# Mixture-of-experts tail of a two-layer block: spread weights, gates and ups taken two blocks at a time, instruction lists ordered anew

**Trace summary.** The page is one execution under the profiler, slowest core; times in us unless marked ns, Lnnn a source line. Parts: engine busy times, 40 slices in busy tenths (PEclk is TensorE's granted clock), DMA queues, the critical chain, the costliest instruction groups (busy, mean ns, idle before and its releaser), DMA issues.

```text
span 155.8 us, 4679 instructions; the slowest of 8 cores (152.1 to 155.8 us)
## 1 busy us (share of the span) xinstructions
PE 146.6 (94%) x1531; PEld 121.6 (78%) x1531; DVE 103.0 (66%) x297; ACT 80.5 (52%) x281; POOL 42.1 (27%) x57
## 2 busy tenths in 40 slices
PE   5969899999999999999999788999999999999992
PEld 1336789998999999788899555776775798998982
DVE  1345799965842547848426578897669987856682
ACT  3013754768794377876531237850646833286220
POOL 1020322228250244502800730831711031100000
PEclk9986999999999999999999999999999999999999
DMA  3999995000000000000000792000000000000000
GB/s 65 201 282 365 330 337 187 2 4 0 0 4 0 4 2 2 6 0 0 4 4 0 243 268 85 6 0 4 0 4 2 0 0 0 4 0 2 6 34 34
DMA packets 3815, 9.71 MB, mean 62 GB/s; under 512 B 720, under 2 KB 1360, under 8 KB 3536
## 3 DMA queue, kind: packets, MB, share of 16 engines
q1 hardware_dynamic: 3792, 9.41, 20.1%
HBM read 9.15 MB, written 0.26 MB: 60 GB/s over the span
## 4 chain that ended last, share of the span: by engine, by line
PE 80%; DVE 7%; issue 4%; DMA 3%; ACT 2%; POOL 1%; DVEq 0%; ACTq 0%; POOLq 0%
PE bank L401 9%; PE bank L346 8%; PE bank L817 8%; PE bank L335 8%; PE bank L1418 6%; PE bank L429 5%; PE bank L415 5%; PE bank L444 5%; DMA kv<-in_kv 3%; PE bank L1483 3%; PE bank L928 3%; PE bank L1273 3%; PE bank L948 2%; PE bank L1262 2%; PE bank L1112 2%
## 5 line engine op out<-in xcount | busy, mean ns | idle before, releaser
L487 ACT ACTIVATE pc_exp<-bank,pc_neg_max 128x128 f32<-128x128 f32 x64 | 22.6, 372 | 7.2 <-DVE pc_neg_max L605 7.2
L649 POOL TENSOR_TENSOR pc_probs<-pc_exp,pc_exp_rsum 128x512 f32<-128x512 f32 x16 | 16.6, 1040 | 34.8 <-DVE pc_exp_rsum L612 23.8
L817 PE MATMUL bank<-zero 128*128 128x512 bf16 x64 | 18.6, 415 | 0.0
L401 PE MATMUL bank<-pc_kvT,pc_q 128*128 128x128 f32 x128 | 16.6, 275 | 0.5 <-DVE pc_q L522 0.5
L522 DVE COPY pc_v<-bank 128x512 f32<-128x512 f32 x16 | 11.0, 685 | 8.2 <-PE bank L346 8.2
L401 PEld LDWEIGHTS bank<-pc_kvT,pc_q 128*128 128x128 f32 x128 | 15.6, 192 | 0.8 <-issue 0.7
L487 ACT ACTIVATION_READ_ACCUMULATOR pc_exp<-bank,pc_neg_max 128x1 f32 x64 | 13.6, 212 | 0.0
L605 DVE TENSOR_REDUCE pc_neg_max<-bank 128x4 f32<-128x512 f32 x16 | 11.0, 685 | 3.1 <-PE bank L401 2.8
L1428 ACT ACTIVATE mg_silu<-bank 128x256 f32<-128x256 f32 x18 | 6.7, 384 | 11.8 <-PE bank L1418 8.4
L498 ACT ACTIVATE pc_probsT<-bank 128x512 f32<-128x512 f32 x16 | 9.5, 602 | 5.4 <-PE bank L415 5.3
L817 PEld LDWEIGHTS bank<-zero 128*128 128x128 bf16 x64 | 6.5, 105 | 6.6 <-issue 2.7
(11 more groups left out here) (195 smaller groups left out, 364.8 us busy)
## 6 DMA issues: line engine op xcount, KB each, us to landing
w<-in_w SPq DMA_DIRECT2D x2, 1024.0 KB, 12.9
wqk<-in_wqk SPq DMA_DIRECT2D x4, 384.0 KB, 8.5
wg<-in_wg SPq DMA_DIRECT2D x1, 576.0 KB, 5.2
wu<-in_wu SPq DMA_DIRECT2D x1, 576.0 KB, 7.7
wd<-in_wd SPq DMA_DIRECT2D x1, 576.0 KB, 7.6
kv<-in_kv SPq DMA_DIRECT2D x2, 256.0 KB, 7.6
wv<-in_wv SPq DMA_DIRECT2D x1, 512.0 KB, 10.0
wout<-in_wout SPq DMA_DIRECT2D x1, 512.0 KB, 10.4
```

Source lines behind the costliest of these rows:

```text
L401: mm = pe.matmul(bank[c % 2][:, k * P:(k + 1) * P], self.q[:, b, h:h + 2, :], self.kvT[:, b, :], start=True, stop=True)
L487: e = act.activation(self.ex[i][:, k, :], bank[i][:, k * P:(k + 1) * P], ACT.Exp, bias=self.nmax[i][:, k:k + 1], scale=-1.0, accum_out=sel ...
L649: pool.tensor_tensor(self.pn[n % 2][:], self.ex[n % 2][:], self.rz[n % 2][:].unsqueeze(2).to_broadcast((P, 4, P)), ALU.mult).then_inc(self ...
L817: pe.matmul(self.bank[:], zero[:, 0:P], zero[:], start=True, stop=True)
```

**Old kernel.**

- median of three runs: 155.84 us (155.56 to 156.79)
- profiled execution: 157.31 us, span 155.8 us on its slowest core (the others 152.1 to 154.1)
- busy, share of the span: PE 146.6 us (94%), DVE 103.0 us (66%), ACT 80.5 us (52%), POOL 42.1 us (27%)
- busy in 135 to 140 us: PE 5.00, DVE 3.21, ACT 3.65
- busy in 145 to 150 us: PE 5.00, DVE 3.27, ACT 1.41
- granted clock from 115 us on: 1.00
- chain that ended last, by engine: PE 80%, DVE 7%, issue 4%, DMA 3%, ACT 2%

**Task.**

```python
def _L1_ffn_ref(x, Wr, Wg, Wu, Wd, Sg, Su, Sd):
    shared = silu(xf @ Sg) * (xf @ Su) @ Sd
    probs = softmax(xf @ Wr, axis=-1)
    topk_p, topk_i = top_k(probs, 2)                       # of 16 experts of 64 columns each
    cw = zeros((T, 16)).at[arange(T)[:, None], topk_i].add(topk_p)
    routed = sum over experts e: (silu(xf @ Wg[e]) * (xf @ Wu[e])) @ Wd[e] * cw[:, e]
    return routed + shared
```

**Change tried.** Both halves: the spread weights of two blocks go side by side into one bank of 512 columns (two products, one semaphore step), and VectorE multiplies them with the two blocks' products in one instruction of 512 columns; their downs follow as a pair. Second half only: the gates of two blocks go into one bank and the ups into another, so that one silu and one product serve two blocks; block 0 stays alone. The second half then has two pairs of banks, (3, 6) and (0, 1), in place of four single banks. All four lists of steps are new, and `tb:5`, a one-column exponential that has ScalarE load its table, moves from shortly before the second router's softmax into the first stage.

```diff
-            gu.append(GateUp(G, 1, later, mw, (3, 6, 0, 1), gu[0], room[1]))
+            gu.append(GateUp(G, 1, later, mw, ((3, 6), (0, 1)), gu[0], room[1]))
 class GateUp:
+        self.wide = 2 if before else 1
+    def turn(self, m):
+        return (m + self.wide - 1) // self.wide
+    def filled(self, m):
+        return m % self.wide == 0
+    def places(self, m):
+        if self.wide == 1:
+            bank = self.G.bank[self.banks[m % len(self.banks)]]
+            return bank[:, 0:HT * P], bank[:, HT * P:2 * HT * P]
+        at = HT * P * ((m + 1) % 2) if m else 0
+        return [self.G.bank[b][:, at:at + HT * P] for b in self.banks[self.turn(m) % 2]]
...
     def tensor(self, pe, k):
-            if m == 2 and self.before:
+            if m == 1 and self.before:
                 pe.wait_ge(*self.before.s_pr.at(BLOCKS))
-            if m >= len(self.banks):
-                pe.wait_ge(*self.s_pr.at(m + 1 - len(self.banks)))
+            if self.turn(m) >= depth:
+                pe.wait_ge(*self.s_pr.at(self.turn(m) + 1 - depth))
...
     def vector(self, dve, k):
-        if at == 2:
-            dve.wait_ge(*self.s_si.at(m + 1))
+        if at == 2 and self.filled(m):
+            turn, (_, up, prod) = self.turn(m), self.whole(m)
+            dve.wait_ge(*self.s_si.at(turn + 1))
+            dve.tensor_tensor(prod, up, self.silu[turn % 2][:, 0:prod.shape[1]], ALU.mult).then_inc(self.s_pr.sem, 1)
 class Mixture:
+    def spread(self, pe, q):
...
+        for i in range(2):
+            mm = pe.matmul(self.G.bank[self.spreads[q % len(self.spreads)]][:, i * HT * P:(i + 1) * HT * P],
+                           self.mw.sel[:, (2 * q + i) * P:(2 * q + i + 1) * P], self.cwT[:], start=True, stop=True)
+        mm.then_inc(self.s_c.sem, 1)
     def vector(self, dve, k):
+            dve.tensor_tensor(self.hid[q % 2][:], G.bank[self.spreads[q % len(self.spreads)]][:], self.gu.pairs[q],
+                              ALU.mult).then_inc(self.s_hd.sem, 1)
 ORDER "tensor", from the end of the first half's scores:
-        "ao0:14 as1:9 ao0:16 idle4:14 ao1:0 mx0:0 idle4:6 mx0:2 ao1:4 idle4:1 mg0:0 idle4:2 mg0:3 idle4:1 ao1:6 "
-        "ao1:8 ao1:12 mx0:10 mx0:9 mg0:6 mg0:9 mx0:11 ao1:10 ao1:14 mg0:12 mx0:13 ao1:16 mg0:15 mg0:18 mx0:16 "
-        "mx0:14 mx0:17 mg0:21 mx0:19 mg0:24 mx1:0 mx0:22 mx0:20 mx0:23 mx1:2 mx0:25:26 mg1:0 mg1:3 mx0:29 mg1:6 "
-        "mx0:28 mg1:9 mx1:9 mg1:12 mx0:31 mg1:15 mx0:32 mx1:11 mx0:35 mx1:10 mx1:13:14 mx1:17 mg1:18 mx1:16 "
-        "mx1:20 mg1:21 mx1:19 mx1:22:23 mg1:24 mx1:26 mx1:25 mx1:28:29 mx1:32 mx1:35 "
+        "as1:2 as1:24 ao0:10 ao0:14 as1:9 ao0:16 idle4:17 ao1:0 mx0:0 idle4:3 ao1:4 mx0:2 mg0:0 ao1:6 ao1:8 "
+        "ao1:12 mg0:3 ao1:10 idle4:1 mx0:10 mg0:6 mg0:9 mx0:9 ao1:14 mx0:11 mg0:12 ao1:16 mx0:16 mg0:15 mg0:18 "
+        "mx0:17 mx0:23 mx1:0 mx0:22 mg0:21 mg0:24 mg1:0 mx1:2 mx0:28 mg1:3 mg1:6 mg1:9 mx0:29 mg1:12 mx0:35 "
+        "mx1:10 mx1:9 mg1:15 mg1:18 mx1:11 mg1:21 mg1:24 mx1:16 mx1:22 mx1:17 mx1:23 mx1:29 mx1:35 mx1:28 "
 ORDER "scalar", end:
-        "as1:11 mx0:1 as1:16 as1:21 mx0:5 mg0:1 mg0:4 mx0:10 mg0:7 mg0:10 ao1:15 mg0:13 mg0:16 mg0:19 mg0:22 "
-        "mx1:1 mg0:25 tb:5 mx1:5 mg1:1 mg1:4 mg1:7 mx1:10 mg1:10 mg1:13 mg1:16 mg1:19 mg1:22 mg1:25 "
+        "mw:5 as1:11 mx0:1 as1:16 as1:21 mx0:5 mg0:1 mg0:4 ao1:15 mg0:7 mx0:10 mg0:10 mg0:13 mg0:16 mg0:19 mx1:1 "
+        "mg0:22 mg0:25 mg1:1 mx1:5 mg1:7 mg1:13 mx1:10 mg1:19 mg1:25 "
 ORDER "vector", end:
-        "mg0:23 mg0:26 mx0:27 mx1:6:8 mg1:2 mg1:5 mx0:30 mx0:33 mg1:8 mg1:11 mx1:12 mx1:15 mg1:14 mx1:18 mx1:21 "
-        "mx0:36 mg1:17 mx1:24 mg1:20 mx1:27 mg1:23 mg1:26 mx1:30 mx1:33 mx1:36 "
+        "mg0:8 ao1:15 mx0:15 mg0:11 mg0:14 ao1:16 ao1:18 mx0:21 mg0:17 ao1:17 mg0:20 mx1:3 mx0:27 mg0:23 mg0:26 "
+        "mx1:4 mg1:2 mx0:33 mx1:6:8 mg1:8 mg1:14 mx0:36 mx1:15 mx1:21 mg1:20 mg1:26 mx1:27 mx1:33 mx1:36 "
```

More of the change, by code:

```diff
@@ L33 @@
 BLOCKS = E1 * F1 // P + 1
+PAIRS = (BLOCKS - 1) // 2
 BIG_HI = float(3814 << 18)
@@ L1376, in pieces @@
 def pieces(*tiles):
-    flat = [x[:].rearrange(form) for x, form in tiles]
-    return [x[:, i * HT * P:(i + 1) * HT * P] for x in flat for i in range(2)]
+    return [x[:].rearrange(form) for x, form in tiles]
 class GateUp:
@@ L1388, in __init__ @@
         self.G, self.mw, self.banks, self.before = G, mw, banks, before
+        self.wide = 2 if before else 1
+        turns = 1 + (BLOCKS - 1) // self.wide
         def sb(name, shape, dt=F32):
@@ L1396, in __init__, with whole, prod @@
         self.zh, self.zl = sb("zT_hi", [P, HT * P], FR), sb("zT_lo", [P, HT * P], FR)
-        self.silu = [sb(f"silu{i}", [P, HT * P]) for i in range(2)]
-        self.prod = (room + [sb(f"prod{i}", [P, HT * P])[:] for i in range(BLOCKS - len(room))])[:BLOCKS]
+        self.silu = [sb(f"silu{i}", [P, self.wide * HT * P]) for i in range(2)]
+        self.pairs = room[:(BLOCKS - 1) // 2]
+        self.first = room[-1][:, 0:HT * P] if len(room) > len(self.pairs) else sb("prod0", [P, HT * P])[:]
         self.s_zh, self.s_zl = sem("s_zh"), sem("s_zl")
         self.s_gu = sem("s_gu", BLOCKS)
-        self.s_si, self.s_pr = sem("s_si", BLOCKS), sem("s_pr", BLOCKS)
+        self.s_si, self.s_pr = (Signal(G.sem(f"mg{half}_{n}"), 0, turns) for n in ("s_si", "s_pr"))
+    def turn(self, m):
[8 more added lines that the diff above has]
+        return [self.G.bank[b][:, at:at + HT * P] for b in self.banks[self.turn(m) % 2]]
+    def whole(self, m):
+        if self.wide == 1 or m == 0:
+            return (*self.places(m), self.prod(m))
+        return (*(self.G.bank[b][:] for b in self.banks[self.turn(m) % 2]), self.pairs[self.turn(m) - 1])
+    def prod(self, m):
+        return self.pairs[(m - 1) // 2][:, (m - 1) % 2 * HT * P:((m - 1) % 2 + 1) * HT * P] if m else self.first
     def tensor(self, pe, k):
@@ L1405, in tensor @@
         if at == 0:
-            bank, mw = self.G.bank[self.banks[m % len(self.banks)]], self.mw
+            mw, depth = self.mw, len(self.banks)
             if m % mw.PIECE == 0:
@@ L1410, in tensor @@
                 pe.wait_ge(*self.s_zl.at(1))
-            if m == 2 and self.before:
+            if m == 1 and self.before:
                 pe.wait_ge(*self.before.s_pr.at(BLOCKS))
-            if m >= len(self.banks):
-                pe.wait_ge(*self.s_pr.at(m + 1 - len(self.banks)))
+            if self.turn(m) >= depth:
+                pe.wait_ge(*self.s_pr.at(self.turn(m) + 1 - depth))
             cols = slice(m * P, (m + 1) * P)
-            for i, name in enumerate(("wg", "wu")):
+            for name, place in zip(("wg", "wu"), self.places(m)):
                 for n, (w, z) in enumerate(((mw.high, self.zh), (mw.low, self.zh), (mw.high, self.zl))):
-                    mm = pe.matmul(bank[:, i * HT * P:(i + 1) * HT * P], w[name][:, cols], z[:], start=(n == 0),
-                                   stop=(n == 2))
+                    mm = pe.matmul(place, w[name][:, cols], z[:], start=(n == 0), stop=(n == 2))
             mm.then_inc(self.s_gu.sem, 1)
@@ L1423, in scalar @@
         m, at = divmod(k, 3)
-        if at == 1:
+        if at == 1 and self.filled(m):
+            turn, (gate, _, prod) = self.turn(m), self.whole(m)
             act.wait_ge(*self.s_gu.at(m + 1))
[L1426 to L1429, removed]
+            if turn >= 2:
+                act.wait_ge(*self.s_pr.at(turn - 1))
+            act.activation(self.silu[turn % 2][:, 0:prod.shape[1]], gate, ACT.Silu).then_inc(self.s_si.sem, 1)
     def vector(self, dve, k):
         m, at = divmod(k, 3)
-        if at == 2:
-            dve.wait_ge(*self.s_si.at(m + 1))
-            dve.tensor_tensor(self.prod[m],
-                              self.G.bank[self.banks[m % len(self.banks)]][:, HT * P:2 * HT * P], self.silu[m % 2][:],
-                              ALU.mult).then_inc(self.s_pr.sem, 1)
+        if at == 2 and self.filled(m):
+            turn, (_, up, prod) = self.turn(m), self.whole(m)
+            dve.wait_ge(*self.s_si.at(turn + 1))
+            dve.tensor_tensor(prod, up, self.silu[turn % 2][:, 0:prod.shape[1]], ALU.mult).then_inc(self.s_pr.sem, 1)
     def gpsimd(self, pool, k):
@@ L1466, in __init__ @@
         self.cwT = sb("weightT", [P, HT * P], FR)
-        self.hid = [sb(f"hid{i}", [P, HT * P]) for i in range(2)]
+        self.hid = [sb(f"hid{i}", [P, 2 * HT * P]) for i in range(2)]
         self.s_zt, self.s_ztc = sem("s_zt"), sem("s_ztc")
@@ L1472, in __init__, with pair @@
         self.s_ct, self.s_ctc = sem("s_ct"), sem("s_ctc")
-        self.s_c, self.s_hd = sem("s_c", BLOCKS - 1), sem("s_hd", BLOCKS - 1)
+        self.s_c, self.s_hd = sem("s_c", PAIRS), sem("s_hd", PAIRS)
         self.s_d, self.s_x = sem("s_d", BLOCKS), sem("s_x")
-    def block(self, k, step):
+    def pair(self, k, step):
         m, at = divmod(k - self.FIRST, 3)
-        return m + 1 if at == step and 0 <= m < BLOCKS - 1 else None
+        return m // 2 if at == step and 0 <= m < BLOCKS - 1 and m % 2 else None
```

(32 more changed lines are left out.)

**Outcome.** Faster: a run takes 1.2% less time than it did.

The changed kernel took 154.14 us (154.00 to 154.61, five executions) against 155.84 us (155.48 to 156.86, five) before: a ratio of 0.9883 with a 95% interval from 0.9834 to 0.9931. A second set beside the same kernel before gave 154.68 us against 155.22 us, a ratio of 0.9968 (0.9942 to 0.9994). In some executions of either kernel (17 of the 48 of before whose clocks are on record, 1 of 17 of the changed one) the clock granted to one core's TensorE halves for a while at the start, which makes the slowest core about 2 us later; the profiled execution of before is one, so traces are compared on core 0 from here on, where it doesn't occur.

The account below looks back on a forecast made before the run. TensorE was taken to bound the kernel from about 122 us to the end. Terms: 0.4 + 0.65 - 0.25 - 0.1 = 0.7 us, plus 0.1 us for the first stage, so 155.84 - 0.8 = 155.0 us, range 153.5 to 156.3 us.

Parts of the forecast that it names:

- The likeliest case: Whole kernel: a time within 1% of the kernel before, chance 0.61, against 0.31 for faster and 0.08 for slower.
- VectorE's saved 1.9 us: Weight and gate products: 0.16 us saved for each of 8 and 4, 1.9 us of VectorE, most off the path.
- The term of 0.4 us for TensorE's remaining waits in the mixture: Near the end: TensorE's idle time ahead of the last eight downs, about 0.4 us, can be gained.
- three products of zeros fewer: Stage waiting for the second half's attention: three fillers fewer, 0.22 us each, 0.65 us gained.
- 0.1 us for the first stage: Long first stage: its new order of steps gains another 0.1 us.
- The wait of 0.25 us for the fifth block's gate: Second half, two pairs of banks: the gate waits for a VectorE product made after the router's top two, 0.25 us lost.
- The uncovered table load: Router's softmax: the 1.28 us load no longer starts ahead; some 5.4 us of TensorE work cover it, 0.1 us lost.

**Why the prediction was right in its total and not in its parts.**

The forecast was 155.0 us, 0.8 us less, in a range from 153.5 to 156.3 us; the measured 154.14 us lies in it. The likeliest case was put within 1%; the first set came out 1.2% faster, the repeated one 0.3%. What every core shows from the first attention scores to the end is the forecast 0.8 us, but that the sum fits is luck: its terms miss in both directions.

**Main cause.** The mixture's end on TensorE, which bounds the kernel there, waits less for VectorE's results: counted by how much later than their pace its products end on core 0 (0.11 us for downs and transposes, 0.12 us for gates, ups and spreads), the waits of the last 23 us are 1.4 us before and 0.8 us after, for the same products. That comes from the pairs of spread weights and the new order together: pairs in the old order lose 1.9 us (138.7 us from the first attention scores to the end against 136.8 us), the new order without the second half's pairs, and so with room for the spreads of two blocks in place of four, loses 0.2 us (137.0 us), and both together win 0.8 us (136.0 us), or 1.0 us when gates and ups stay single (135.8 us). The new order puts all gates and ups ahead of the last downs. With one block's spread to a bank TensorE then waits for a weight product before each further spread, 0.74 us at the longest, with nothing left to fill the wait; with two blocks' spreads to a bank those waits are gone. Whether the room alone would do this, with VectorE's instructions single, no run shows.

**That TensorE bounds the end, and VectorE's saved 1.9 us lie mostly off the path:** right. VectorE's busy time fell by 1.3 us on core 0, the time by 0.8 us. (The 1.9 us came from adding up whole instruction times of 0.42 us; two of them back to back take 0.75 us, so the saving is smaller.) With four more silus and four more products (single gates and ups) the kernel was 0.2 us faster, not slower.

**The term of 0.4 us for TensorE's remaining waits in the mixture:** this is the step that failed, in both directions. I looked only at the last wait, ahead of the last eight downs (0.42 us by the starts of the products, 0.50 us by their ends), and took it as all gained. By the ends 0.29 us of it stays: after the change 32 downs follow each other, and the seventeenth waits for VectorE. What I did not count is larger: before, TensorE lost 0.54 us around the router's two transposes (0.37 us for VectorE's weights, 0.17 us for a bank) and 0.15 us in two spreads near the end; none of these is left. Part of it showed as idle time: on the slowest core before, TensorE was busy for 4.81 of the 5.00 us from 140 to 145 us. Against them stand a wait of 0.24 us for a bank behind the transposes and one of 0.21 us within the first half's downs at 131.3 us. So on core 0 the stretch from the last output product of the attention (128.7 us before, 128.5 us after) to the last sum shrank by 0.6 us.

**The term of 0.65 us for three products of zeros fewer, and 0.1 us for the first stage:** too large. Core 0 ended the attention only 0.2 us earlier. Where the zeros are gone TensorE now waits, 0.22 us ahead of the first gate at 118.78 us and again here: core 0 after, the outputs of the second half's attention (the first 16 products of them behind the wait),

```profile
119.98 1.07 PE L1274 MATMUL bank<-ao_probsT,kv_values 128*32 128x128 f32 x16 [0.25 <-DVE ao_probsT L1307]
```

and the product before them starts at 119.45 us, 0.53 us earlier, where 0.12 us is the pace. These products are fillers of a wait for another engine; taking them out shows the wait and doesn't shorten it. The 0.1 us for the new order of the first stage did not come either: with the new lists up to the end of the second half's scores alone, the rest as in the kernel before, the kernel took 0.4 us more from the first scores to the end.

**The wait of 0.25 us for the fifth block's gate, as its bank is emptied only after the router's top two:** right, and to its size, though the prediction gives no working for the size. The gate starts 0.38 us after the router's transposes with pairs of banks and 0.13 us after them with single banks, and the run with single ones was 0.2 us faster.

**The uncovered table load, 0.1 us:** the load does lie in the router's chain, and TensorE's other products do cover it; what it costs is not settled. On core 0 after,

```profile
135.76 1.28 ACT L1574 ACT_TABLE_LOAD   x1 [0.24 <-DVE mx_neg_max L1594]
137.05 0.27 ACT L1574 ACTIVATE mx_probs<-bank,mx_neg_max 128x16 f32<-128x16 f32 x1
```

the load starts only when VectorE's reduction for the softmax is there, and the exponential comes 1.37 us after that; before, with the load asked for ahead, it came 0.67 us after it. The router's last step ends at 140.32 us, 1.4 us later than before, and TensorE has other products up to 140.69 us: covered by 0.37 us. But VectorE empties the fifth block's bank right behind the router's last step, at 140.24 us, so the later exponential may be what makes the wait of 0.25 us just told; no run kept the early load with the new lists. The Trainium skill ("ScalarE: Activation LUTs", "What ACT_TABLE_LOAD costs") gives 1283 ns for the load and some 1380 ns of drain, 2.66 us for every switch. The load agrees; a drain of that length doesn't show here, as the exponential starts 0.01 us behind the load's end and the silu before it ended 0.24 us ahead of it. By an estimate from the page's 2.66 us, the router would have ended 1.4 us later than it did, and TensorE's cover would have been 1 us short.

**The rest of the measured 1.7 us.** 0.8 us is on every core. The other 0.9 us of the first set is in how late the slowest core gets its inputs and its clock, which repeated executions do not confirm as a gain: two of the five executions of before in the first set (156.79 and 156.86 us) lie some 1 us above the other three, and the second set shows 0.5 us in all. The new lists up to the end of the second half's scores, put alone into the kernel before, gave no gain in the first stage. Whether the change alters how often a core starts late was not settled; nor were the first half's pairing and the moved table load tried by themselves.

**What to carry to other kernels.**

When a product of engine A must wait for engine B block by block, putting two blocks into one bank pays, here, by letting A's list run ahead, not by the instruction time that B saves; so pair and order have to be changed together, and each alone can lose. Count waits over the whole stretch that one engine bounds before pricing the last one, and count them from product to product: where records of 0.27 us follow each other every 0.11 us, a pause of up to 0.16 us shows as no idle time at all, and one of 0.42 us shows as 0.26 us. Before crediting a removed filler, ask what it filled: its time comes back only if the awaited result comes earlier too.

**What the runs showed of the hardware that was not expected.**

A gate product that follows a down looks slow in the trace and is not. Its successor starts 0.20 us behind it, where one that follows a gate product starts 0.12 us behind (core 0 before):

```profile
144.43 0.61 PE L1483 MATMUL bank<-wd,mx_hid 128*128 128x128 f32 x4
144.79 0.36 PE L1418 MATMUL bank<-mg_zT_hi,mw_wg_high 128*128 128x256 f32 x1
144.99 0.28 PE L1418 MATMUL bank<-mg_zT_hi,mw_wg_low 128*128 128x256 f32 x1
145.11 0.28 PE L1418 MATMUL bank<-mg_zT_lo,mw_wg_high 128*128 128x256 f32 x1
```

But the gate itself starts only 0.03 us behind the last of the four downs, where 0.11 us is the pace of downs. By the ends of the records (145.04, 145.15, 145.27 and 145.39 us) TensorE keeps its pace of 0.11 to 0.12 us through the change from one kind to the other, so the change costs nothing here. Read starts alone, and eight such places make a cost of 0.6 us that is not there.

Two cores of one execution with nearly the same start can be granted different clocks. Core 5 of the kernel before, and then core 6, from 7 to 14.5 us; the columns are the busy time of PE, PEld, DVE, ACT and POOL, the granted clock, the share of DMA and GB/s:

```profile
7.00:9.00 2.00, 1.62 (x11) 0.62 (x9) 0.83 (x6) 0.27 (x1) 0.81 (x1) 1.00 0.99 250
9.00:10.50 1.50, 0.70 (x3) 0.41 (x3) 1.11 (x4) 0.39 (x2) 0.20 (x1) 1.00 0.95 283
10.50:14.50 4.00, 4.00 (x35) 3.06 (x35) 3.13 (x8) 1.81 (x5) 0.00 (x0) 1.00 1.03 377
```

```profile
7.00:9.00 2.00, 1.45 (x11) 0.65 (x9) 0.92 (x7) 0.08 (x1) 0.72 (x1) 1.00 0.96 245
9.00:10.50 1.50, 0.61 (x3) 0.41 (x3) 1.10 (x4) 0.58 (x2) 0.29 (x1) 1.00 0.98 277
10.50:14.50 4.00, 4.00 (x23) 2.18 (x23) 2.05 (x6) 0.50 (x2) 0.00 (x0) 0.57 1.01 372
```

From 9 to 10.5 us TensorE was idle for 0.80 us on core 5 and 0.89 us on core 6, from 7 to 9 us for 0.38 and 0.55 us; then core 6 ran at a mean of 0.57, mostly at 1.2 GHz, while core 5 stayed at 2.4 GHz. Five products of zeros took 2.34 us there and 1.24 us on core 5, and core 6 came to its first scores at 19.0 us, core 5 at 17.3 us.
